# Keys kept as three parts, early keys moved into the passes of attention 1, and a double buffer with an earlier first half in attention 3

**Profile.** How to read it: one execution, slowest core, us unless ns; L and a number is a source line. 1 busy time by engine, 2 the same in 40 slices (tenths; PEclk the granted TensorE clock), 3 DMA queues, 4 the chain that set the end, 5 groups by cost and what they waited for, 6 DMA issues and landing times.

```text
span 2697.7 us, 58908 instructions
## 1 busy us (share of the span) xinstructions
PE 2377.7 (88%) x23163; PEld 749.5 (28%) x23163; DVE 2334.0 (87%) x2629; ACT 2153.8 (80%) x4104; POOL 257.1 (10%) x720
## 2 busy tenths in 40 slices
PE   4799999999999999499757758999999999999986
PEld 2322222222222222122332222222222222222224
DVE  5799999999999996499645569999999999999945
ACT  3599999999999999289425536999999999999971
POOL 3601110101000001100010000000000100000000
PEclk7799999999999999699778878999999999999998
DMA  8511111111111100210121030111111111111000
GB/s 252 176 30 39 41 43 38 47 36 39 34 30 30 36 26 5 80 34 31 32 82 37 25 103 14 31 29 30 41 33 30 30 40 33 30 30 37 13 3 8
DMA packets 83215, 118.56 MB, mean 44 GB/s; under 512 B 13200, under 2 KB 63848, under 8 KB 82944
## 3 DMA queue, kind: packets, MB, share of 16 engines
q1 hardware_dynamic: 77680, 108.03, 13.4%
q0 software_dynamic: 2000, 3.61, 0.8%
q10 hardware_dynamic: 3264, 3.15, 0.4%
HBM read 72.64 MB, written 33.30 MB: 39 GB/s over the span
## 4 chain that ended last, share of the span: by engine, by line
PE 69%; DVE 15%; ACT 5%; DMA 4%; SPq 3%; issue 3%; POOL 1%; ACTq 0%; DVEq 0%; POOLq 0%
PE ps L1559 68%; DVE maxima L1311 11%; ACT probs L1113 3%; DMA k_cross<-probs 1%; DMA o_self<-acc_out 1%; ACT probs L1070 1%; SPq L497 1%; DVE maxima L1270 1%; SPq L626 1%; SPq L658 1%; POOL probs L816 1%; DVE stats L1202 0%; SPq L618 0%; PE ps L1565 0%; DMA scratch<-o_self 0%
## 5 line engine op out<-in xcount | busy, mean ns | idle before, releaser
L1311 DVE TENSOR_REDUCE maxima<-ps 128x1 f32<-128x920 f32 x1792 | 1891.2, 1110 | 79.6 <-PE ps L1559 79.4
L1113 ACT ACTIVATE probs<-ps 128x512 f32<-128x512 f32 (+1 forms) x3264 | 1762.4, 594 | 132.9 <-PE ps L1559 132.7
L1559 PE MATMUL ps<-probs,v_stage 128*16 128x256 f32 x14208 | 1160.9, 393 | 0.6 <-ACT acc_out L1102 0.4
L1559 PE MATMUL ps<-k_stages,q_stages 64*128 64x460 bf16 (+2 forms) x4032 | 754.3, 372 | 143.0 <-DVE maxima L1311 57.0
L1559 PE MATMUL ps<-q_stages,k_stages 64*128 64x512 bf16 (+1 forms) x3712 | 727.9, 382 | 69.9 <-ACT probs L1070 42.9
L1559 PEld LDWEIGHTS ps<-k_stages,q_stages 64*128 64x128 bf16 x4032 | 193.5, 93 | 1010.4 <-issue 545.2
L1559 PEld LDWEIGHTS ps<-probs,v_stage 128*16 128x16 f32 x14208 | 237.0, 94 | 409.0 <-issue 363.0
L1270 DVE TENSOR_REDUCE maxima<-ps 128x2 f32<-128x1024 f32 (+1 forms) x224 | 239.8, 1106 | 105.2 <-PE ps L1559 102.5
L1070 ACT ACTIVATE probs<-ps 128x512 f32<-128x512 f32 x448 | 224.2, 554 | 66.1 <-PE ps L1559 64.9
L1559 PEld LDWEIGHTS ps<-q_stages,k_stages 64*128 64x128 bf16 x3712 | 187.6, 93 | 302.0 <-ACT probs L1113 73.6
L822 POOL COPY v_stage<-by_key 128x400 f32<-128x400 f32 x64 | 33.0, 516 | 907.4 <-PE ps L1559 869.9
(11 more groups left out here) (233 smaller groups left out, 929.7 us busy)
## 6 DMA issues: line engine op xcount, KB each, us to landing
k_stages<-k_cross SPq DMA_DIRECT2D x64, 300.4 KB
k_stages<-k_cross SPq DMA_DIRECT2D x64, 300.0 KB
q_stages<-q_cross SPq DMA_DIRECT2D x256, 48.0 KB
k_cross<-probs SPq DMA_DIRECT2D x24, 384.0 KB, 3.5
scratch<-acc_out SPq DMA_DIRECT2D x496, 16.0 KB
k_cross<-probs SPq DMA_DIRECT2D x24, 256.0 KB, 4.0
q_stages<-q_self SPq DMA_DIRECT2D x60, 96.0 KB
o_self<-acc_out SPq DMA_DIRECT2D x112, 32.0 KB
```

The source lines that it names most:

```text
L1113: return nc.scalar.activation(probs[0:m, probs_slot(a, j, i), :], ps[0:m, b_bank(a, use), :], ACT.Exp, scale=float(E) ** -0.5)
L1311: nc.vector.tensor_reduce(maxima[:, at, seg:seg + 1], ps[:, A_BANK + 2 * (g % 2):A_BANK + 2 * (g % 2) + 2, 0:a.segment], AX_XY, ALU.max).t ...
L1559: return nc.tensor.matmul(out_, lhsT, rhs, start=start, stop=stop)
```

**Old kernel.**

- median of three runs: 2703.37 us
- profiled execution: 2699.43 us, span 2697.7 us
- busy, share of the span: TensorE, VectorE, ScalarE, GpSimd: 88%, 87%, 80%, 10%
- busy, 200 to 900 us (passes of `cross0`), the same order: 675.27, 686.88, 652.97, 65.62 of 700 us
- busy, 1420 to 1500 us (in `self1`), the same order: 58.23, 40.63, 41.50, 6.53 of 80 us
- share of the 16 DMA engines busy, 0 to 50 us and 50 to 100 us: 0.96 and 0.61
- chain that ended last: TensorE, VectorE, ScalarE, DMA, SyncE's queue: 69%, 15%, 5%, 4%, 3%

**Reference program.**

```python
x = x + cross(_layernorm(x), ctx, mask)     # "cross0": 16 heads of 8, 1024 queries, 6404 masked keys
x = x + block(_layernorm(x))                # "self0": 1024 queries and keys; then a mixture of experts
x = x + decoder(_layernorm(x), ctx)         # "self1", causal; "cross1", 6404 keys; then a feed-forward
x = x + moe(x)                              # mixture of experts with a shared one
# every attention:
p = softmax(where(mask, q @ k.T * E ** -0.5, -inf))
o = p @ v
```

**Patch.** Keys of the long attentions are stored as three parts in one DMA, and the six rows are made when a head is staged, by three DMAs a side instead of one. The setup has eight part buffers instead of four, its first query job comes sixth, and the mask is turned into its row on 13 partitions and goes over DRAM. The early keys leave the setup: in passes 1 to 13 of `cross0`, one bank of keys is projected at step 8 into the rotating PSUM banks, copied twice by ScalarE, and split with GpSimd. In the short attentions the sums alternate between two buffers with a semaphore each, the sums are stored before the next heads are staged, and the staging of a pair is spread over two passes. In `self1` the first half is finished during the last pass, and its layer norm, projection and split come before those of the second half.

```diff
-        a.jobs = k_jobs + q_jobs
+        a.jobs = k_jobs[:5] + q_jobs[:1] + k_jobs[5:] + q_jobs[1:]
+    a.splits = 8 if a.masked else 4
-    a.late_step = 5
+    a.late_step = 4 if causal else 5
+    a.early_step = 8
+    a.early_pass = {1 + e: e for e in range(early_jobs)}
...
+        def acc_copy(a, j):
+            if a.cross or (a.n - 1 - j) % 2 == 0:
+                return acc_out[:]
+            return xn[:, 0:QT, :].rearrange("p t d -> p (t d)")
...
-            a.k_dram = dram("k_" + a.name, [TERMS, P, a.keys], BF16)
+            a.k_dram = dram("k_" + a.name, [3 if a.cross else TERMS, P, a.keys], BF16)
...
             queue.wait_ge(sem("split_part3"), a.jobs_before + i + 1)
+            if job_dmas(a, i) == 1:
+                queue.dma_start(a.k_dram[:, :, c0:c0 + n].rearrange("a p c -> p a c"), src).then_inc(done, DMA)
+                return
...
             def stage_keys(a, j):
-                    sp.dma_start(dst[base:base + ROW_MAX, 0:count],
-                                 a.k_dram[:, h * E:(h + 1) * E, first:first + count]).then_inc(done, DMA)
+                    for parts in (3, 2, 1):
+                        sp.dma_start(dst[row:row + parts * E, 0:count],
+                                     a.k_dram[0:parts, h * E:(h + 1) * E, first:first + count]).then_inc(done, DMA)
+                        row += parts * E
+            def store_early(e):
+                sp.wait_ge(sem("early_part3"), e + 1)
+                for part in range(3):
+                    sp.dma_start(cross1.k_dram[part, :, c0:c0 + n],
+                                 early_parts[part][:, 0:n]).then_inc(sem("early_stored"), DMA)
...
                 # short_attention, SyncE, pass j
-                    if half == 0 and pair >= 1 and pair + a.ring - 1 < H // 2:
-                        ...
-                        stage(pair + a.ring - 1)
+                    if 1 <= j < a.n - 1:
+                        store_out(j - 1)
                     if a.turn_step[j] != 0 and j + 1 < a.n:
                         put_maxima(j + 1)
-                    if 1 <= j < a.n - 1:
-                        store_out(j - 1)
+                    if pair >= 1 and pair + a.ring - 1 < H // 2:
+                        ...
+                        stage(pair + a.ring - 1, half)
...
+            def split_early(e):          # GpSimd
+                pool.wait_ge(sem("early_taken"), e + 1)
+                nc.gpsimd.tensor_tensor(whole, whole, early_parts[0][:, 0:n], ALU.subtract).then_inc(sem("early_rest"), 1)
+                pool.wait_ge(sem("early_part2"), e + 1)
+                nc.gpsimd.tensor_tensor(early_parts[2][:, 0:n], whole, early_parts[1][:, 0:n],
+                                        ALU.subtract).then_inc(sem("early_part3"), 1)
...
+            def take_early(e):           # ScalarE
+                src = ps[:, b_bank(cross0, use), 0:n]
+                nc.scalar.activation(early_whole[:, 0:n], src, ACT.Copy)
+                nc.scalar.activation(early_parts[0][:, 0:n], src, ACT.Copy).then_inc(sem("early_taken"), 1)
+            def early_part2(e):
+                act.wait_ge(sem("early_rest"), e + 1)
+                nc.scalar.activation(early_parts[1][:, 0:n], early_whole[:, 0:n],
+                                     ACT.Copy).then_inc(sem("early_part2"), 1)
...
-                    if j == a.n - 1:
-                        act.wait_ge(sem(a.name + "_late"), 1)
-                    elif j >= 1:
-                        act.wait_ge(sem(a.name + "_acc_free"), j * 4 * DMA)
-                    nc.scalar.activation(acc_out[:], ps[:, ACC_BANK, :],
+                    if j >= 2:
+                        act.wait_ge(acc_free(j - 2), acc_free_count(a, j - 2))
+                    nc.scalar.activation(acc_copy(a, j), ps[:, ACC_BANK, :],
...
-                wait_stored(act, early, len(early.jobs) - SPLITS, len(early.jobs))
...
+            def self1_taken(b):          # VectorE
+                add_late_values(self1, b, b, b, z)
+                add_result("self1", b, 2 + b, z, z, rows=(H - 2) * E)
+                ln_stats(b, z)
+            short_attention(self1, first_attended=lambda: self1_taken(0))
+            ln_apply(0, z, z, "d_g1", "d_be1")
+            self1_taken(1)
+            split(cross1, 0, 1)
+            ln_apply(1, z, z, "d_g1", "d_be1")
...
+            def project_early(e):        # TensorE
+                use = early_use(e)
+                bank_free(use)
+                mm(ps[:, b_bank(a, use), 0:keys], flat(W["k_cross1"]),
+                   ctxT[:, c0:c0 + keys]).then_inc(sem(a.name + "_scores"), 1)
+                        if t == a.early_step and j in a.early_pass:
+                            project_early(a.early_pass[j])
...
+            def self1_end(b):
                 is_attended(self1, b)
                 turn_back(b, 2 + b, (H - 2) * E)
+            short_attention(self1, xT, flat(W["v_self1"]), self1_end)
```

More of the change, by code:

```diff
@@ L171, in cross_plan @@
     a.half_step = 10
+    a.early_step = 8
+    a.early_tile = a.step_tiles[a.early_step + 1][0]
+    a.early_pass = {1 + e: e for e in range(early_jobs)}
+    a.uses = [("turn", 0)]
+    for j in range(a.n):
+        for i in range(a.key_tiles):
+            if i == a.turn_tile and j + 1 < a.n:
+                a.uses.append(("turn", j + 1))
+            if i == a.early_tile and j in a.early_pass:
+                a.uses.append(("early", a.early_pass[j]))
+            a.uses.append(("tile", j, i))
+    a.use_of = {use: i for i, use in enumerate(a.uses)}
+    a.before = {kind: list(itertools.accumulate((use[0] == kind for use in a.uses), initial=0))
+                for kind in ("turn", "tile", "early")}
     n, banks = len(a.max_units), ceil_div(a.key_tiles, 4)
-    a.fill = [("values", i, n * (i + 1) // banks - (n * (i + 1) % banks == 0)) for i in range(banks)]
-    a.fill += [("key", i, 2 * i + 1) for i in range(early_jobs)]
-    a.fill = [[(kind, i) for kind, i, at in a.fill if at == g] for g in range(n)]
+    a.fill = [(i, n * (i + 1) // banks - (n * (i + 1) % banks == 0)) for i in range(banks)]
+    a.fill = [[i for i, at in a.fill if at == g] for g in range(n)]
     a.job_banks = [i % 3 for i in range(ceil_div(keys, BANK) + HALVES)] if masked else [6, 0]
@@ L264, in transformer @@
-        for a in [early] + attentions:
+        MASK_FULL, MASK_REST = S // BANK, S % BANK
+        drop_rows = probs_b[0:MASK_FULL + 1, 0:BANK // 2].bitcast(BF16)
+        mask_in = probs_b[0:MASK_FULL + 1, BANK // 2:BANK // 2 + BANK // 4].bitcast(U8)
+        drop_dram = dram("drop_row", [1, S], BF16)
+        for a in attentions:
+            part_words = a.splits * 3 * BANK // 2
             if a is cross0:
-                a.rest = scratch[:, SPLITS * BANK:2 * SPLITS * BANK]
+                a.rest = scratch[:, 0:a.splits * BANK]
@@ L371, in transformer @@
             before = attentions[:attentions.index(a)]
-            a.jobs_before = sum(len(b.jobs) for b in before) + (a is not cross0) * len(early.jobs)
+            a.jobs_before = sum(len(b.jobs) for b in before)
             a.banks_before = sum(len(b.v_banks) for b in before)
-            a.k_dram = dram("k_" + a.name, [TERMS, P, a.keys], BF16)
+            a.k_dram = dram("k_" + a.name, [3 if a.cross else TERMS, P, a.keys], BF16)
             a.q_dram = dram("q_" + a.name, [TERMS, P, N], BF16)
@@ L417, in tile_use, with early_use @@
         def tile_use(a, j, i):
-            return 1 + j * (a.key_tiles + 1) + i + (i >= a.turn_tile and j + 1 < a.n)
+            return a.use_of["tile", j, i]
         def turn_use(a, j):
-            return 0 if j == 0 else 1 + (j - 1) * (a.key_tiles + 1) + a.turn_tile
+            return a.use_of["turn", j]
+        def early_use(e):
+            return cross0.use_of["early", e]
         def pair_turn_use(a, j):
@@ L453, in q_rest_count, with contexts_at, ctx_in @@
             return (1 + (a is self1)) * 2 * a.sides * DMA
+        def contexts_at(i):
+            if i == len(cross0.jobs) or cross0.jobs[i][0] == "q":
+                return []
+            c = cross0.jobs[i][1] // BANK
+            return [b for b in (range(CTX_AHEAD + 1) if c == 0 else [c + CTX_AHEAD]) if b < len(cross0.v_banks)]
+        def ctx_in(t):
+            load = t // 4
+            first = 8 if load >= 8 else load
+            together = 6 if load >= 8 else 1
+            return sem(f"ctx_in{first}"), together * DMA
         def b_bank(a, use):
@@ L465, in max_goal, with job_dmas @@
             return min(a.n * n, a.ahead + j * n + t + 1 + sum(t >= at for at in a.more_at))
-        JOB_DMAS = 3
+        def job_dmas(a, i):
+            return 1 if a.cross and a.jobs[i][0] == "k" else 3
         def stored(a, i):
-            if a is not early and i == len(a.jobs) - 1:
+            if i == len(a.jobs) - 1:
                 return sem("q1_stored")
-            return sem(a.name + f"_stored{i % SPLITS}" if a.masked else a.name + "_stored")
```

(72 more changed lines are left out.)

261 lines of the change are left out of this document (104 added, 157 removed).

**Effect.** Faster: a run takes 1.1% less time than it did.

The changed kernel takes 2673.16 us (median of four runs, 2672.55 to 2674.14) against 2703.1 us (2700.16 to 2707.34): the ratio is 0.9886, with a 95% interval of 0.9874 to 0.9898. That is 30 us off, where 57 were forecast. The two traced executions lie only 25.3 us apart (spans of 2697.7 and 2672.4 us), since the one before ran at the fast end of its kernel's times and the one after is the slowest of its four.

What follows compares the result with a forecast made beforehand. The prediction took key stores, then VectorE, to bound the setup, and nearly full engines the early passes; 25 - 15 + 22 + 8 + 5 + 12 = 57 us off, giving 2646 us, range 2618 to 2676 us.

Steps and rivals of the forecast that it cites:

- 22 us on the staging: self1 (attention 3): one sum buffer waits behind staging, 23.8 us a pair against 18.4 us; four pairs give 22 us.
- 8 us on the second buffer: self1 (attention 3): the second sum buffer gives about 8 us more over the attention.
- Setup, 25 us forecast: Setup up to the first exponential: fewer key bytes, eight buffers, earlier first query and no early keys give about 25 us.
- 12 were forecast: Setup up to the first maxima scores: half the key bytes, eight buffers and an earlier first query take 12 us off.
- Early keys in 13 passes, 15 us forecast: cross0 (attention 1): ScalarE copies, TensorE projection and a held bank cost 1.2 us a pass, 15 us in all.
- Attention 2, 5 us forecast: self0 (attention 2), which is denser than self1: perhaps 5 us off.
- from attention 3 to attention 4, 12 us off forecast: Last exponentials to cross1's scores: first half's sums, layer norm, split and staging overlap last pass and second half, about 12 us.

Runs made afterwards that it cites:

- the run with six stagings ahead: Changed kernel, but keys of slots 1 to 3 of attention 4 staged only after the queries are stored and staged; slot 0 stays ahead: 2649.7 us, ratio 0.9805.

**Why the prediction was right in direction and twice too large.**

The forecast was 2646 us, 57 us off, with a range of 2618 to 2676 us. The kernel came out at 2673 us, 30 us off. It lies inside the range, 3 us from its slow end, and that is luck: nothing in the working of the forecast allowed for the loss of 14.7 us told below. The stretches here are those between the marks of the two traces, which lie 25.3 us apart; a "sums copy" is ScalarE's copy of a pass's sums out of PSUM, and "before" is the kernel before the change.

**Main cause of the gain.** Attention 3 became 33.6 us shorter and the setup 23.9 us. In attention 3 the copies of the sums no longer wait for a store that stood behind the staging of the next heads: 23.3 us of such waits between 1400 and 1535 us went to none. The prediction said so and put 22 us on the staging and 8 us on the second buffer. The sum was nearly right, the split was not: with the new order and a single buffer the stretch took 123.6 us, with the old order and two buffers 122.7 us, with both 121.0 us, against 154.6 us before, with neither. The two are two remedies for one wait, and their gains do not add. No run of the changed kernel took both away; that it is one wait is read from ScalarE's waits for the store of the sums, 2.3 us with the single buffer and none in either kernel with two. The second buffer was not needed: with the new order and one buffer the whole kernel took 2672.4 us.

**Setup, 25 us forecast.** It gave 23.9 us: 8.8 us until the first scores (12 were forecast) and 15.1 us between those and the first sums (13). Between the two marks, stores of keys stood in the chain of waits before, and VectorE's maxima stand there now. This is read from the two traces; no run took the setup apart, so it is not shown what the half key bytes, the eight buffers, the earlier query job and the missing early keys each gave.

**Early keys in 13 passes, 15 us forecast.** They cost 19.6 us, 1.5 us a pass instead of 1.2, and all of it in the passes that have early work: 31.7 us against 30.1. The reasons given were three copies on ScalarE, a projection on TensorE with hardly any room, and a rotating bank that is held. The first two made most of it, but either alone was enough for the greater part: with the projection cut to 8 columns 14.9 us stayed, with the copies and what follows them cut 14.1 us, with both cut 5.0 us. ScalarE's idle time of 2 us a pass was not free room: in 180 us of such passes it still waits 11.4 us for TensorE (12.2 before), while TensorE's waits for ScalarE's exponentials grew from 5.7 to 14.8 us. How much of this is the work itself and how much the bank that it holds stays open.

**Attention 2, 5 us forecast.** The number came out, the place did not. The forecast was for the passes of attention 2, and there it gave nothing (144.9 us before and after). The 5.0 us came on the way to attention 3 (103.5 us against 108.5): the sums of its second half are loaded 14.3 us ahead of its last sums copy instead of 10.6. With the old order of the queue put back the lead was 10.5 us, the way 110.4 us and the kernel 2679.2 us.

**The step that failed: from attention 3 to attention 4, 12 us off forecast.** It lost 14.7 us instead. That is 26.7 us of the 31.7 us between the forecast (57 us off) and the two traces (25.3 us off). The prediction had the first half's sums, layer norm, split and staging overlap the last pass and the second half. For the arithmetic that worked, at half the size; what it left out is SyncE's queue behind it. The way in two parts, up to the end of the split of the first half's queries and from there on:

| | attention 3's last sums copy to queries split | queries split to first scores of attention 4 |
|---|---|---|
| before | 20.3 us | 8.1 us |
| changed kernel | 14.5 us | 28.7 us |
| changed kernel, keys of three of four heads staged behind the queries | 13.2 us | 7.2 us |
| changed kernel, keys in six rows again | 13.3 us | 11.5 us |

The arithmetic gave 5.8 us, and the store and staging of the queries lost 20.6 us. The queries were split by 1544.7 us. Their store stands behind the staging of four heads' keys, which the three-part layout had turned from 8 DMAs into 24. The issue of the 24 took 19.6 us; the store was issued from 1548.4 us on, its three DMAs took 9.8 us to issue, and the last one 15.5 us to land, against 3.7 us before. So attention 4's scores began at 1573.4 us. With three of the four heads' keys staged behind the queries they began at 1548.8 us and the kernel took 2649.7 us; with the keys in six rows again, 8 DMAs in the old place, at 1556.1 us and 2653.2 us. Both runs show the loss to be the stagings' and not the arithmetic's. The way as a whole is then 8.1 and 3.7 us shorter than before the change, so that the 12 us were too much even without the loss.

Why 24 stagings hold up a store so long shows in the DMA engines: while they ran, 1 to 3 tenths of the 16 engines were busy, at mostly 70 to 110 GB/s, and with the same bytes in 8 stagings 3 to 4 tenths, at mostly 120 to 165 GB/s. One tenth, at 37 to 75 GB/s, went on from 1559 to 1569 us, and the store landed at 1569.8 us. The Trainium skill, on the page "DMA: Bandwidth & Descriptors", section "Why a DMA increments its semaphore by 16 and not by 1", says that a DMA runs on the largest number of engines up to 16 that divides the slowest dimension of both its sides, dimensions of size 1 left out, on the lowest-numbered ones. By that rule an estimate for six rows of 8 (6 in DRAM, 48 partitions) is 6 engines of 16, or 0.38, and for three, two and one rows of 8 it is 3, 2 and 8 engines, or 0.19, 0.13 and 0.50; the traces' 3 to 4 tenths and mostly 1 to 3 tenths agree, though they do not show the three kinds apart. The section "Queues, rings and completion order" of the same page says that each DMA engine takes its descriptors in the order of the ring. A store over all the engines would then wait for the few that are behind; the store of 15.5 us and the tenth that went on up to its landing agree, but no trace here shows the single engines. No run changed the width alone: the six rows changed the number of DMAs and their shape together.

The marks leave a loss of 2.9 us from attention 4's first scores to the end: 1.9 us ahead of its first sums copy and 1.1 us behind its last one, while its passes took 930.1 us as before (930.2). No run looked into them, and the setup alone moved by up to 2.5 us between traces.

**What to carry to other kernels.**

When work is moved ahead, look at what the queue that has to carry its result will be issuing at that moment; here the store was ready at 1544.7 us and left the queue from 1548.4 us on, behind 24 prefetches that were harmless before, when nothing was ready yet. Before adding up the gains of two remedies, ask whether they remove the same wait. Idle time of an engine in a tightly coupled pass is no free room: ScalarE idled 2 us in a pass of 30.1 us, and yet with 1.6 us of copies and an almost empty projection the pass grew to 31.4 us.

**What the runs showed of the hardware that was not expected.**

The same 2.4 MB of keys moved at mostly 120 to 165 GB/s as 8 DMAs of 48 rows each, and at mostly 70 to 110 GB/s as 24 DMAs of 24, 16 and 8 rows. The store of 128 partitions behind the 24 landed 15.5 us after the issue of its last DMA, and 2.7 us after it with six stagings that had left the queue 11 us earlier. Issuing slowed too: SyncE took 11.3 us for the first 18 of the 24 stagings, 8.3 us for the last six and 9.84 us for the three stores behind them, against 1.61 us for the same three stores in the run with six stagings ahead.
